# A convolution and routed experts on one core: the experts' matmul operands as scaled pairs of fp16 parts

## The chip, the cores and the metric

One NeuronCore of a Trainium2 chip runs the whole program. The metric is the device time of one execution in microseconds (us), as the median of several runs. The trace of one profiled execution is read beside it; its engines are TensorE (PE, with PEld for its weight loads), VectorE (DVE), ScalarE (ACT), GpSimd (POOL) and SyncE (SP, which issues DMAs).

## What is computed

`x` and `ctx` are 16 x 512 x 1024 in fp32. The reference, cut to what matters:

```
x = x + tanh(g_xattn) * conv_mixer(ctx, ctx, layernorm(x))      # 64 heads of 8, causal convolution of length 1024
z = layernorm(x);  w = z @ W_r + b_r                             # one routing weight per token
top 256 of the 512 tokens of each batch, those above the smallest of them count
h = gelu_tanh(z_top @ W1 + b1)                                   # 1024 -> 4096
y = h @ W2 + b2                                                  # 4096 -> 1024
x = x + tanh(g_ffn) * (scatter_add(w * y) + z where not selected)
```

`conv_mixer` forms the products k_i v_j within a head, convolves each with the head's kernel along the 1024 positions, and contracts with q. 32 blocks of 128 tokens are selected in all (16 batches x 2).

## The kernel before

`build` (line 53) runs three stages, each a block of instruction streams, one per engine, that meet at semaphores. `setup` makes fp16 parts of the convolution's kernels. `conv` (line 156) is the convolution stage, `experts` (line 743) the routed feed-forward stage. The order of each engine's work is written out by hand.

**Convolution.** It has 8 stages of 16 steps, 128 steps in all, step n being one head of one half of the batches. TensorE's step (line 717) has 108 matmuls in fp16, three for each of 36 blocks (high by high, low by high, high by low parts), each a 128 x 128 block of a Toeplitz matrix against 288 columns. They come in four quarters of 18, 24, 30 and 36 matmuls. A quarter's `y_ps` banks are read by VectorE's `quarter` (line 512: L526, L528, L531, L532), and TensorE may start quarter q only when VectorE is done with quarter q - 2. In the third and fourth quarter VectorE also makes the products for the step after next (`products`, line 536: L542, L544), and small operations stand between. ScalarE copies and rounds, GpSimd makes low parts and sums. Steps come in pairs (k = 0, 1), and SyncE's `step` (line 288) issues per pair a row of ctx, a row of x to finish, a row of x to prepare (`load_x`, L269, after ScalarE's `scale_x` of the pair's first step), per step the two Toeplitz parts of the step after next (`kernels`, L276, after the step's last matmul), and the store.

**Experts.** 8 passes, each with four blocks of 128 tokens (512 columns) and 8 groups of 4 tiles of 128 hidden units. Every operand is split into a high and a low part in fp32r (a 4-byte format of TensorE), and every product is three matmuls of 128 x 128 weights against 512 columns. In a group TensorE runs `hidden` four times (L1245, 24 matmuls each: W1 tile by x) and then `down` for 8 output chunks (L1254, 12 matmuls each: h by W2). So a group has 96 + 96 matmuls, and the stage 64 groups, 12288 matmuls. A split is two instructions: ScalarE copies into the high part (L976 for W1, L1013 for W2, L1019 for h, L980 for x) and VectorE subtracts it from the fp32 source to make the low part (L1128, L1174, L1176, L1138). VectorE also adds the output chunks to `acc` (L1191). Tiles of W1 and W2 come by DMA into rings of four. In five of a pass's groups ScalarE and VectorE also route the next pass (`weigh`, `place`) or normalize its rows (L1133), which TensorE then turns (`turn`, L1231).

The code that this leans on:

```
# split_w1 on ScalarE and on VectorE (lines 972 and 1126)
A.activation(w1h[f % 2][:], w1r[f][:], ACT.Copy).then_inc(w1h_ready, 1)
V.tensor_tensor(w1l[f % 2][:], w1r[f][:], w1h[f % 2][:].bitcast(F32), ALU.subtract).then_inc(w1l_ready, 1)
```

**The start of the experts**, for the first pass, has nothing of the matmuls beside it. SyncE's `begin` (line 866) loads two batches of x1 (2 MB each), W_r and b_r to all partitions, the first tiles of W1 and W2, and last b1 by hidden unit (`b1c`, 4096 words of 4 bytes). VectorE's `begin` (line 1140) waits for W_r and b_r, weighs batch 0 and batch 1, splits the first two W1 tiles, and places batch 0 and batch 1, each after GpSimd has sent the weights through HBM (`wall`) to all partitions. Then rows are gathered, normalized, turned and split, and the first matmul starts.

Of the kernel before, what the change touches and what calls it, by code (L numbers as in the profile page):

```python
# [18 lines left out]
ALU = mybir.AluOpType  # L19
# [32 lines left out]
def build(nc, x, ctx, g_xattn, g_ffn, kern, D, W_r, b_r, W1, b1, W2, b2, out):  # L52
# [21 lines left out]
    wall = nc.dram_tensor("wall", [B, S], F32).ap()  # L74
    xr = x.rearrange("b s l -> (b s) l")
# [4 lines left out]
    with top:  # L80
        ident = top.enter_context(nc.sbuf_tensor("ident", [P, P], F32))
        gates = top.enter_context(nc.sbuf_tensor("gates", [P, 4], F32))
        kinv_col = top.enter_context(nc.sbuf_tensor("kinv_col", [P, NG], F32))
        tg_x, tg_f = gates[:, 2:3], gates[:, 3:4]
# [71 lines left out]
def conv(nc, v):  # L156
# [4 lines left out]
    ident, kinv_col, tg_x = v["ident"], v["kinv_col"], v["tg_x"]  # L161
    HLB = HALF * BH
# [14 lines left out]
    with ExitStack() as c:  # L177
# [19 lines left out]
        sc = sb("sc", [P, 12], F32)  # L197
        y_ps = pb("y_ps", [P, YB, BH, YW])
# [16 lines left out]
        sum_step, f_moved = sem("sum_step"), sem("f_moved")  # L215
        block = c.enter_context(nc.Block())
# [45 lines left out]
        def _(sp):  # L262
# [240 lines left out]
        def _(dve):  # L503
# [153 lines left out]
            def step(s, par, u, fin, prep, more):  # L657
# [18 lines left out]

            dve.sem_inc(x1_ready, 1)
# [5 lines left out]
            stages(dve, step, prepare, finish, begin)  # L683

# [58 lines left out]
def experts(nc, v):  # L743
# [9 lines left out]
    x1, wall, outr, tg_f, ident = (v[k] for k in ("x1", "wall", "outr", "tg_f", "ident"))  # L753
    W_r, b_r, W1, b1, W2, b2 = (v[k] for k in ("W_r", "b_r", "W1", "b1", "W2", "b2"))
# [11 lines left out]
    C_TWO, C_SPLIT = 2, RING  # L766
    assert TT == TOK and CH == KT == 2 * TT
    NA, NB = 12, 17
    with ExitStack() as c:
        def sb(n, s, d=F32): return c.enter_context(nc.sbuf_tensor(n, s, d))  # L770
        def sem(n): return c.enter_context(nc.semaphore(n))
        xTh, xTl = (sb(n, [P, KT, NT], F32R) for n in ("xTh", "xTl"))
        hh, hl = (sb(n, [P, FT, NT], F32R) for n in ("hh", "hl"))
# [3 lines left out]
        w1h = [sb(f"w1h{k}", [P, KT, P], F32R) for k in range(2)]  # L777
        w1l = [sb(f"w1l{k}", [P, KT, P], F32R) for k in range(2)]
        w2r = [sb(f"w2r{k}", [P, L]) for k in range(RING)]
        w2h, w2l = (sb(n, [P, FT, L], F32R) for n in ("w2h", "w2l"))  # L780
        b1c = sb("b1c", [P, DFF // P])
        get_row, put_row = sb("get_row", [P, TOK], I32), sb("put_row", [P, TOK], I32)
# [30 lines left out]
        bias_in = sem("bias_in")  # L813
        w1_in, w2_in = [sem(f"w1_in{k}") for k in range(RING)], [sem(f"w2_in{k}") for k in range(RING)]
# [38 lines left out]
        def _(sp):  # L853
# [12 lines left out]
            def begin():  # L866
                for k in range(2):
                    sp.dma_start(x1t[k][:], tiles(x1, k)).then_inc(first_in[k], 16)
# [3 lines left out]
                with nc.allow_non_contiguous_dma("b1 by hidden unit"):  # L872
                    sp.dma_start(b1c[:], b1.rearrange("(c p) -> p c", p=P)).then_inc(bias_in, 16)
# [95 lines left out]
        def _(act):  # L969
            A = nc.scalar  # L970

            def split_w1(F, f):
# [3 lines left out]
                A.activation(w1h[f % 2][:], w1r[f][:], ACT.Copy).then_inc(w1h_ready, 1)  # L976

            def turn_high(p, k):
                act.wait_ge(turned, KT * p + k + 1 + 2)
                A.activation(xTh[:, k, :], t_ps[k % 2][:], ACT.Copy).then_inc(xh_ready, 1)  # L980
# [12 lines left out]
            def begin():  # L993
                for k in range(2):
                    deviations(k)
                split_w1(0, 0)
# [7 lines left out]
            def group(p, g, last, more, weighs=None, places=None):  # L1004
                n = p * GROUPS + g
                for f in range(FT):
# [4 lines left out]
                    if f == 0:  # L1011
                        act.wait_ge(o_done, CH * n + TOK)
                    A.activation(w2h[:, f, :], w2r[f][:], ACT.Copy).then_inc(w2h_ready, 1)  # L1013
# [3 lines left out]
                                 bias=b1c[:, bass.ds(g * FT + f, 1)]).then_inc(gelu_done, 1)  # L1017
                    act.wait_ge(gelu_done, 2 + F + 1)
                    A.activation(hh[:, f, :], hf[f % 2][:], ACT.Copy).then_inc(hh_ready, 1)  # L1019
# [13 lines left out]
        def _(dve):  # L1033
# [102 lines left out]
            def turn_low(p, k):  # L1136
                dve.wait_ge(xh_ready, KT * p + k + 1)
                V.tensor_tensor(xTl[:, k, :], t_ps[k % 2][:], xTh[:, k, :].bitcast(F32), ALU.subtract).then_inc(xl_ready, 1)  # L1138
# [18 lines left out]
            def group(p, g, last, more, weighs=None, places=None):  # L1157
# [11 lines left out]
                for f in range(FT):  # L1169
# [4 lines left out]
                    V.tensor_tensor(w2l[:, f, :], w2r[f][:], w2h[:, f, :].bitcast(F32), ALU.subtract).then_inc(w2l_ready, 1)  # L1174
                    dve.wait_ge(hh_ready, F + 1)
                    V.tensor_tensor(hl[:, f, :], hf[f % 2][:], hh[:, f, :].bitcast(F32), ALU.subtract).then_inc(hl_ready, 1)  # L1176
# [8 lines left out]
                for i in range(CH):  # L1185
# [5 lines left out]
                    V.tensor_tensor(a, a, o_ps[i % TOK][:], ALU.add).then_inc(o_moved, 1)  # L1191
# [124 lines left out]
```

## Time and profile before

| | |
|---|---|
| median of 3 runs | 4977.63 us (4974.52 to 4978.33) |
| the profiled execution's own time | 4978.39 us |
| its span in the trace | 4976.9 us |
| TensorE busy | 4726.3 us, 95% of the span |
| VectorE, ScalarE, GpSimd busy | 2982.9, 1908.7, 1890.6 us |
| granted TensorE clock, mean | 0.982 |
| data moved by DMA | 598.02 MB |

A time is the device's; the span runs from the first to the last instruction of the trace, and 1.5 us lie around it. Busy shares are means over stages with different limits: the convolution takes about the first 1980 us, the experts the rest. A matmul's recorded duration overlaps its neighbours', so the spacing of their starts is what a stream of them costs. A row names the tile written and the tiles read, the shape and the source line.

### The profile page before, as it was taken

The page shows a single profiled execution, that of the slowest core. Times are in us where ns is not written, and L with a number is a line of the kernel's source. Part 1 is how long each engine was busy: PE and PEld are TensorE (multiplying, and loading weights), DVE is VectorE, ACT ScalarE, POOL GpSimd, SP SyncE. Part 2 cuts the span into 40 slices and gives each one's busy share as a digit, 9 for nine tenths or more (in the row PEclk, how much of TensorE's full clock was granted, in tenths as well). Part 3 has the DMA queues.
Part 4 walks back from the last instruction along what each step waited for, and adds up shares of the span by engine and source line. Part 5 has one row for each costly group of instructions (what it writes and reads, how often), then busy time and mean ns, then how long its engine had stood idle before and what let it go on. Part 6 is the DMA issues. An engine that isn't in the chain of part 4 may idle for free.

```text
span 4976.9 us, 84354 instructions
## 1 busy us (share of the span) xinstructions
PE 4726.3 (95%) x28032; PEld 3875.6 (78%) x28032; DVE 2982.9 (60%) x6140; ACT 1908.7 (38%) x3008; POOL 1890.6 (38%) x1442
## 2 busy tenths in 40 slices
PE   3999999999999998199999999999999999999997
PEld 2888888888888876088888888888888888888885
DVE  4777777777777765455455465464564564564433
ACT  4444444444444432133333333333333333332232
POOL 0999999999999997100000000000000000000000
PEclk9999999999999999599999999999999999999998
DMA  2323333333333322645364454454543544652432
GB/s 93 76 72 116 110 103 106 117 105 101 113 110 105 103 80 89 188 137 155 95 148 152 131 144 147 136 126 137 170 122 124 152 120 135 170 144 89 126 101 55
DMA packets 416503, 598.02 MB, mean 120 GB/s; under 512 B 24208, under 2 KB 287376, under 8 KB 416336
## 3 DMA queue, kind: packets, MB, share of 16 engines
q1 hardware_dynamic: 385264, 478.27, 34.4%
q0 software_dynamic: 31072, 117.48, 7.9%
q8 instruction: 109, 1.79, 0.1%
q14 instruction: 58, 0.48, 0.0%
HBM read 511.46 MB, written 84.22 MB: 120 GB/s over the span
## 4 chain that ended last, share of the span: by engine, by line
PE 56%; DMA 1%; DVE 1%; issue 0%; ACT 0%; POOL 0%; DVEq 0%; SPq 0%; POOLq 0%; ACTq 0%
PE h_ps L1245 28%; PE o_ps L1254 28%; PE xt_ps L1231 1%; DMA out_dram<-x1t,put_row 0%; DMA br_all<-in_L_ffn_b_r_dram 0%; DMA wall<-w_col 0%; DVE x1t L1133 0%; DMA x1t<-x,get_row 0%; DVE junk L1060 0%; DVE rst L1047 0%; ACT hf L1016 0%; DVE rst L1048 0%; ACT x1t L989 0%; ACT hh L1019 0%; DMA w_row<-wall 0%
## 5 line engine op out<-in xcount | busy, mean ns | idle before, releaser
L729 PE MATMUL y_ps<-kvh,toep 128*128 128x288 f16 x9216 | 1743.6, 286 | 16.6 <-POOL kvl L359 13.0
L729 PE MATMUL y_ps<-kvl,toep 128*128 128x288 f16 x4608 | 1318.9, 286 | 0.0
L729 PEld LDWEIGHTS y_ps<-kvh,toep 128*128 128x128 f16 x9216 | 902.4, 98 | 239.9 <-issue 13.4
L1245 PE MATMUL h_ps<-xTh,w1h 128*128 128x512 f32 x2048 | 800.1, 391 | 1.7 <-DVE xTl L1138 1.6
L1254 PE MATMUL o_ps<-w2h,hh 128*128 128x512 f32 x2048 | 800.5, 391 | 0.0
L1245 PE MATMUL h_ps<-xTh,w1l 128*128 128x512 f32 x2048 | 798.0, 390 | 0.0
L1245 PE MATMUL h_ps<-xTl,w1h 128*128 128x512 f32 x2048 | 797.8, 390 | 0.0
L1254 PE MATMUL o_ps<-w2h,hl 128*128 128x512 f32 x2048 | 797.4, 389 | 0.0
L1254 PE MATMUL o_ps<-w2l,hh 128*128 128x512 f32 x2048 | 797.0, 389 | 0.0
L1191 DVE TENSOR_TENSOR acc<-acc,o_ps 128x512 f32<-128x512 f32 x512 | 345.8, 685 | 566.6 <-PE o_ps L1254 566.6
L359 POOL TENSOR_TENSOR kvl<-kv,kvh 128x1152 f16<-128x1152 f32 x256 | 603.8, 2380 | 108.8 <-ACT kvh L457 108.5
L365 POOL TENSOR_TENSOR prod<-prod 128x1024 f32<-128x1024 f32 x256 | 604.7, 2362 | 44.8 <-DVE prod L532 44.8
L457 ACT ACTIVATE kvh<-kv 128x1152 f16<-128x1152 f32 x256 | 297.9, 1164 | 701.8 <-PE y_ps L729 505.5
L1176 DVE TENSOR_TENSOR hl<-hf,hh 128x512 fp32r<-128x512 f32 x256 | 177.2, 692 | 645.2 <-ACT hh L1019 645.2
L526 DVE TENSOR_TENSOR prod<-y_ps,qx 128x512 f32<-128x512 f32 x512 | 352.2, 688 | 345.6 <-PE y_ps L729 327.4
L729 PEld LDWEIGHTS y_ps<-kvl,toep 128*128 128x128 f16 x4608 | 451.2, 98 | 109.8
L1013 ACT ACTIVATE w2h<-w2r 128x1024 fp32r<-128x1024 f32 x256 | 268.3, 1048 | 692.4 <-PE o_ps L1254 692.4
L1245 PEld LDWEIGHTS h_ps<-xTh,w1h 128*128 128x128 f32 x2048 | 385.1, 188 | 82.8 <-issue 3.2
L1245 PEld LDWEIGHTS h_ps<-xTh,w1l 128*128 128x128 f32 x2048 | 385.1, 188 | 80.6
L1245 PEld LDWEIGHTS h_ps<-xTl,w1h 128*128 128x128 f32 x2048 | 385.2, 188 | 79.5
L1254 PEld LDWEIGHTS o_ps<-w2h,hl 128*128 128x128 f32 x2048 | 384.4, 188 | 80.0
L1254 PEld LDWEIGHTS o_ps<-w2l,hh 128*128 128x128 f32 x2048 | 384.6, 188 | 78.6
(136 smaller groups left out, 5520.7 us busy)
## 6 DMA issues: line engine op xcount, KB each, us to landing
w1r<-in_L_ffn_W_dram SPq DMA_DIRECT2D x257, 512.0 KB, 7.2
w2r<-in_L_ffn_W_dram SPq DMA_DIRECT2D x257, 512.0 KB, 6.0
toep<-kpad SPq DMA_DIRECT2D x256, 256.0 KB, 3.9
x_row<-in_x_dram SPq DMA_DIRECT2D x66, 512.0 KB, 3.4
c_row<-in_ctx_dram SPq DMA_DIRECT2D x65, 512.0 KB, 5.1
f_row<-in_x_dram SPq DMA_DIRECT2D x65, 512.0 KB, 3.3
out_dram<-x1t POOLq DMA_DIRECT2D x16, 2048.0 KB, 8.2
x<-f_row SPq DMA_DIRECT2D x60, 512.0 KB, 5.3
```

The source lines that it names most:

```text
L359: G.tensor_tensor(kvl[k][:, a], kv[half][:], kvh[k][:, a], ALU.subtract).then_inc(kvl_ready, 1)
L365: G.tensor_tensor(b[:, :, 0:32], b[:, :, 0:32], b[:, :, 32:64], ALU.add).then_inc(sum_step, 1)
L457: A.activation(kvh[k][:, half * HALF:(half + 1) * HALF], kv[half][:], ACT.Copy).then_inc(kvh_ready, 1)
L526: V.tensor_tensor(t[:, :, 0:FULL * HD].rearrange("p a (d i) -> p a d i", d=FULL), yd, slide(qx[k], both, r * QLB), ALU.mult)
L729: ins = T.matmul(y_ps[:, at % YB, :, 0:PAIRS], toep[k][:, tp, d], kvp[k][:, mt], start=(mt == 0 and q == 0), stop=(mt == lt and q == 2))
L1013: A.activation(w2h[:, f, :], w2r[f][:], ACT.Copy).then_inc(w2h_ready, 1)
L1176: V.tensor_tensor(hl[:, f, :], hf[f % 2][:], hh[:, f, :].bitcast(F32), ALU.subtract).then_inc(hl_ready, 1)
L1191: V.tensor_tensor(a, a, o_ps[i % TOK][:], ALU.add).then_inc(o_moved, 1)
L1231: ins = T.transpose(t_ps[k % 2][:, q * P:(q + 1) * P], xg[:, q, k * P:(k + 1) * P], ident[:])
L1245: ins = T.matmul(h_ps[k][:], w[k][:, kt, :], xx[:, kt, :], start=(kt == 0 and j == 0), stop=(kt == KT - 1 and j == 2))
L1254: ins = T.matmul(o_ps[q][:], ha[:, f, q * P:(q + 1) * P], w[:, f, d * 512:(d + 1) * 512], start=(start and f == 0 and j == 0), stop=(stop ...
```

## The change

The operands of the experts' matmuls become fp16 in place of fp32r, still a high and a low part each and still three matmuls a product. fp16 has a narrow range, so each operand is first multiplied by a power of two: a fixed 128 for x, and for W1, W2 and h one that comes from the largest magnitude of W1, W2 and b1. The largest magnitudes of W1 and W2 are found in the convolution stage: at each of its 128 steps SyncE loads one 128th of W1 and of W2 (128 x 256 words each, 256 KB together) and VectorE reduces it, with the maximum so far, into one column (`w_part`, 128 x 2 x 257 words read). At the experts' start the maxima go through HBM to all partitions, and a chain of small operations makes the scales. ScalarE's copies get a scale operand, and VectorE's subtractions (and the adds to `acc`) become `scalar_tensor_tensor`, which multiplies and subtracts (or adds) in one instruction. The load of `b1c` moves to the front of SyncE's `begin`.

Not shown in the cut: `hh`, `hl`, `w1h`, `w1l`, `w2h`, `w2l` change their type like `xTh` and `xTl`; the copies into `w2h`, `hh` and `xTh` get a scale like that into `w1h`, the gelu gets `scale=h_back`, and ScalarE's `begin` waits for `scale_ready` before its two `split_w1`; `w2l`, `hl` and `xTl` are made like `w1l`; and `scales` has nine more operations on 128 x 1 to 128 x 4 words after its reduction, most of them behind a wait for the one before.

The diff, cut to its core:

```
@@ conv, SyncE
+            def weights(n):
+                sp.wait_ge(w_part_read, n + 1)
+                for j, W in enumerate((W1, W2)):
+                    sp.dma_start(w_part[:, j, 1:CHUNK + 1], bass.AP(W.tensor, n * CHUNK, [[PART, P], [1, CHUNK]])).then_inc(w_part_in, 16)
...
                 for k in range(2):
                     n = s * GR + 2 * u + k
+                    weights(n)
                     if more:
                         sp.wait_ge(y_done, C_DONE + NL * n + NL)
                         kernels(n + 2, k)
@@ conv, VectorE, at the end of each step
+                    dve.wait_ge(w_part_in, 32 * n + 32)
+                    dve.wait_ge(w_part_read, n + 1)
+                    V.tensor_reduce(w_part[:, :, 0 if k else CHUNK + 1], w_part[:, :, k:k + CHUNK + 1], AX_X, ALU.max,
+                                    apply_absolute_value=True).then_inc(w_part_read, 1)
...
+            V.memset(w_part[:, :, 0], 0.0).then_inc(w_part_read, 1)
...
+            V.tensor_copy(w_peak[:], w_part[:, :, 0])
@@ experts
-        xTh, xTl = (sb(n, [P, KT, NT], F32R) for n in ("xTh", "xTl"))
+        xTh, xTl = (sb(n, [P, KT, NT], F16) for n in ("xTh", "xTl"))
...
@@ experts, SyncE, begin
+                with nc.allow_non_contiguous_dma("b1 by hidden unit"):
+                    sp.dma_start(b1c[:], b1.rearrange("(c p) -> p c", p=P)).then_inc(bias_in, 16)
                 for k in range(2):
                     sp.dma_start(x1t[k][:], tiles(x1, k)).then_inc(first_in[k], 16)
...
                 load(0, 0)
-                with nc.allow_non_contiguous_dma("b1 by hidden unit"):
-                    sp.dma_start(b1c[:], b1.rearrange("(c p) -> p c", p=P)).then_inc(bias_in, 16)
+                sp.wait_ge(peak_ready, 1)
+                sp.dma_start(peaks, peak[:]).then_inc(peak_out, 16)
+                sp.wait_ge(peak_out, 16)
+                sp.dma_start(peak_all[:], bass.AP(peaks.tensor, 0, [[0, P], [1, 4 * P]])).then_inc(peak_in, 16)
@@ experts, ScalarE
-                A.activation(w1h[f % 2][:], w1r[f][:], ACT.Copy).then_inc(w1h_ready, 1)
+                A.activation(w1h[f % 2][:], w1r[f][:], ACT.Copy, scale=w1_scale).then_inc(w1h_ready, 1)
...
@@ experts, VectorE
-                V.tensor_tensor(w1l[f % 2][:], w1r[f][:], w1h[f % 2][:].bitcast(F32), ALU.subtract).then_inc(w1l_ready, 1)
+                V.scalar_tensor_tensor(w1l[f % 2][:], w1r[f][:], w1_scale, w1h[f % 2][:], ALU.mult,
+                                       ALU.subtract).then_inc(w1l_ready, 1)
...
-                    V.tensor_tensor(a, a, o_ps[i % TOK][:], ALU.add).then_inc(o_moved, 1)
+                    V.scalar_tensor_tensor(a, o_ps[i % TOK][:], o_back, a, ALU.mult, ALU.add).then_inc(o_moved, 1)
+            def largest():
+                V.tensor_copy(peak[:, 0:2], w_peak[:])
+                V.memset(peak[:, 3:4], 0.0)
+                dve.wait_ge(bias_in, 16)
+                V.tensor_reduce(peak[:, 2:3], b1c[:], AX_X, ALU.max, apply_absolute_value=True).then_inc(peak_ready, 1)
+            def scales():
+                dve.wait_ge(peak_in, 16)
+                cs.mark(V.tensor_reduce(peak[:], peak_all[:].rearrange("p q c -> p c q"), AX_X, ALU.max)); cs.sync()
...
+                dve.sem_inc(scale_ready, 1)
             def begin():
...
                 for k in range(2):
                     for i in range(CH + 1):
                         weigh(k, k, i, True)
+                    if k == 0:
+                        largest()
+                scales()
                 split_w1(0, 0)
                 split_w1(1, 1)
```

## Rows read from the trace of the kernel before

**Rows 1.** three stretches: busy us of PE, PEld, DVE, ACT, POOL; clock; DMA; GB/s
```profile
250.00:1900.00 1650.00, 1647.84 (x13585) 1346.02 (x13584) 1248.54 (x3116) 777.19 (x1562) 1555.24 (x1142) 1.00 0.36 103
...
1990.00:2114.00 124.00, 15.37 (x76) 10.74 (x76) 59.30 (x162) 20.32 (x24) 14.60 (x19) 0.51 0.61 191
...
2470.00:4560.00 2090.00, 2085.22 (x9348) 1723.38 (x9347) 1133.78 (x1873) 744.30 (x896) 105.99 (x114) 1.00 0.50 140
```

**Rows 2.** the chain of waits, a piece of the experts: start us, us, what
```profile
2204.18 21.76 PE h_ps L1245 x96
```

**Rows 3.** groups by shape, TensorE, experts and convolution: count, busy us, mean ns
```profile
L1245 PE MATMUL h_ps<-xTh,w1h 128*128 128x512 f32 x2048 | 800.1, 391 | 1.7 <-DVE xTl L1138 1.6
...
L1245 PEld LDWEIGHTS h_ps<-xTh,w1h 128*128 128x128 f32 x2048 | 385.1, 188 | 82.8 <-issue 3.2
...
L729 PEld LDWEIGHTS y_ps<-kvl,toep 128*128 128x128 f16 x4608 | 451.2, 98 | 109.8
```

**Rows 4.** timeline of TensorE, convolution: start us, us, what
```profile
1022.30 0.29 PE L729 MATMUL y_ps<-kvl,toep 128*128 128x288 f16 x1
...
1028.18 0.29 PE L729 MATMUL y_ps<-kvl,toep 128*128 128x288 f16 x1
```

**Rows 5.** groups by shape, VectorE, the whole span
```profile
L556 DVE TENSOR_REDUCE sc<-c_row 128x1 f32<-128x1024 f32 x65 | 79.3, 1220 | 74.4 <-DMA c_row<-in_ctx_dram 74.4
...
L1128 DVE TENSOR_TENSOR w1l<-w1r,w1h 128x1024 fp32r<-128x1024 f32 x257 | 314.4, 1224 | 44.3 <-ACT w1h L976 44.2
...
L1060 DVE SCALAR_TENSOR_TENSOR junk<-x1t,mv,wr_all 128x1024 f32<-128x1024 f32 x64 | 81.8, 1278 | 0.2
...
L1176 DVE TENSOR_TENSOR hl<-hf,hh 128x512 fp32r<-128x512 f32 x256 | 177.2, 692 | 645.2 <-ACT hh L1019 645.2
...
L637 DVE SCALAR_TENSOR_TENSOR f_row<-f_ps,coef,f_row 128x512 f32<-128x512 f32 x120 | 89.9, 749 | 41.9 <-issue 22.3 <-PE f_ps L710 12.2 <-DMA f_row<-in_x_dram 7.4
```

**Rows 6.** timeline of VectorE, convolution, around the ends of two steps
```profile
1028.89 0.28 DVE L544 TENSOR_TENSOR kv<-cx_ps,ctxT 128x128 f32<-128x128 f32 x1
...
1032.44 0.69 DVE L526 TENSOR_TENSOR prod<-y_ps,qx 128x512 f32<-128x512 f32 x1 [1.90 <-PE y_ps L729]
...
1017.46 0.69 DVE L526 TENSOR_TENSOR prod<-y_ps,qx 128x512 f32<-128x512 f32 x1 [1.47 <-PE y_ps L729]
```

**Rows 7.** timeline of SyncE in the same step of the convolution
```profile
1021.36 0.33 SPq L269 DMA_DIRECT2D x_row<-in_x_dram  x1
```

**Rows 8.** the page's DMA issues: count, KB each, median us to landing
```profile
toep<-kpad SPq DMA_DIRECT2D x256, 256.0 KB, 3.9
```

**Rows 9.** the chain of waits at the experts' start
```profile
2018.32 13.24 DMA br_all<-in_L_ffn_b_r_dram
...
2043.69 0.24 DVE w_col L1072
...
2055.99 0.24 DVE w_col L1072
...
2068.59 3.59 DMA w_row<-wall
...
2072.20 0.75 DVE junk L1083 x2
```

**Rows 10.** timeline of VectorE at the experts' start
```profile
2058.54 0.74 DVE L1083 TENSOR_SCALAR_CACHE_REDUCE junk<-w_row,w_col 128x512 f32<-128x512 f32 x1
...
2068.45 0.22 DVE L1121 TENSOR_SCALAR slot_gate<-found,gates 128x2 f32<-128x2 f32 x1
```

**Rows 11.** DMA issues at the experts' start
```profile
b1c<-in_L_ffn_b_dram SPq DMA_DIRECT2D x1, 16.0 KB, 8.6
```

**Rows 12.** DMA packets between 2034 and 2035 us, all queues
```profile
DMA packets 2386, 0.02 MB, mean 18 GB/s; under 512 B 2385, under 2 KB 2385, under 8 KB 2385
```

**Rows 13.** DMA issues of the first 40 us
```profile
kinv_col<-kinv SPq DMA_DIRECT2D x1, 2.0 KB, 2.1
```

**Rows 14.** who TensorE waited for from 2114 to 4942 us
```profile
PE xt_ps L1231 <- DVE x1t L1133: 6.5, 7, 0.9
```

More of the change, by code:

```diff
@@ L161, in conv @@
     ident, kinv_col, tg_x = v["ident"], v["kinv_col"], v["tg_x"]
+    w_peak, W1, W2 = v["w_peak"], v["W1"], v["W2"]
+    PART = W1.shape[0] * W1.shape[1] // P
+    CHUNK = PART // (STAGES * GR)
+    assert W2.shape[0] * W2.shape[1] == PART * P and CHUNK * STAGES * GR == PART
     HLB = HALF * BH
@@ L776, in experts @@
         w1r = [sb(f"w1r{k}", [P, KT, P]) for k in range(RING)]
-        w1h = [sb(f"w1h{k}", [P, KT, P], F32R) for k in range(2)]
-        w1l = [sb(f"w1l{k}", [P, KT, P], F32R) for k in range(2)]
+        w1h = [sb(f"w1h{k}", [P, KT, P], F16) for k in range(2)]
+        w1l = [sb(f"w1l{k}", [P, KT, P], F16) for k in range(2)]
         w2r = [sb(f"w2r{k}", [P, L]) for k in range(RING)]
-        w2h, w2l = (sb(n, [P, FT, L], F32R) for n in ("w2h", "w2l"))
+        w2h, w2l = (sb(n, [P, FT, L], F16) for n in ("w2h", "w2l"))
         b1c = sb("b1c", [P, DFF // P])
+        peak, peak_all = sb("peak", [P, 4]), sb("peak_all", [P, P, 4])
+        power, scale = sb("power", [P, 4]), sb("scale", [P, 5])
+        w1_scale, w2_scale, h_scale, h_back, o_back = (scale[:, k:k + 1] for k in range(5))
         get_row, put_row = sb("get_row", [P, TOK], I32), sb("put_row", [P, TOK], I32)
@@ L995, in begin @@
                     deviations(k)
+                act.wait_ge(scale_ready, 1)
                 split_w1(0, 0)
@@ L1012, in group @@
                         act.wait_ge(o_done, CH * n + TOK)
-                    A.activation(w2h[:, f, :], w2r[f][:], ACT.Copy).then_inc(w2h_ready, 1)
+                    A.activation(w2h[:, f, :], w2r[f][:], ACT.Copy, scale=w2_scale).then_inc(w2h_ready, 1)
                     act.wait_ge(h_done, C_TWO + F + 1)
@@ L1016, in group @@
                     A.activation(hf[f % 2][:], h_ps[f % 2][:], ACT.Gelu_apprx_tanh,
-                                 bias=b1c[:, bass.ds(g * FT + f, 1)]).then_inc(gelu_done, 1)
+                                 bias=b1c[:, bass.ds(g * FT + f, 1)], scale=h_back).then_inc(gelu_done, 1)
                     act.wait_ge(gelu_done, 2 + F + 1)
-                    A.activation(hh[:, f, :], hf[f % 2][:], ACT.Copy).then_inc(hh_ready, 1)
+                    A.activation(hh[:, f, :], hf[f % 2][:], ACT.Copy, scale=h_scale).then_inc(hh_ready, 1)
                 if more or not last:
@@ L1137, in turn_low @@
                 dve.wait_ge(xh_ready, KT * p + k + 1)
-                V.tensor_tensor(xTl[:, k, :], t_ps[k % 2][:], xTh[:, k, :].bitcast(F32), ALU.subtract).then_inc(xl_ready, 1)
+                V.scalar_tensor_tensor(xTl[:, k, :], t_ps[k % 2][:], X_SCALE, xTh[:, k, :], ALU.mult,
+                                       ALU.subtract).then_inc(xl_ready, 1)
+            def largest():
[4 more added lines that the diff above has]
+            def scales():
+                cs = Chain(dve, scale_step)
+                dve.wait_ge(peak_in, 16)
+                cs.mark(V.tensor_reduce(peak[:], peak_all[:].rearrange("p q c -> p c q"), AX_X, ALU.max)); cs.sync()
+                cs.mark(V.tensor_scalar(peak[:], peak[:], TINY, None, ALU.max)); cs.sync()
+                cs.mark(V.tensor_scalar(power[:].bitcast(I32), peak[:].bitcast(I32), EXPONENT, None, ALU.bitwise_and)); cs.sync()
+                cs.mark(V.scalar_tensor_tensor(peak[:, 3:4], power[:, 0:1], float(L), power[:, 2:3], ALU.mult, ALU.add)); cs.sync()
+                cs.mark(V.tensor_scalar(power[:, 2:3].bitcast(I32), peak[:, 3:4].bitcast(I32), EXPONENT, None,
+                                        ALU.bitwise_and)); cs.sync()
+                cs.mark(V.reciprocal(scale[:, 0:3], power[:, 0:3])); cs.sync()
+                cs.mark(V.tensor_scalar(scale[:, 0:2], scale[:, 0:2], W_TOP, None, ALU.mult))
+                cs.mark(V.tensor_scalar(h_scale, h_scale, H_TOP, None, ALU.mult))
+                cs.mark(V.tensor_scalar(h_back, power[:, 0:1], 1.0 / (W_TOP * X_SCALE), None, ALU.mult))
+                cs.mark(V.tensor_scalar(o_back, power[:, 1:2], power[:, 2:3], 1.0 / (W_TOP * H_TOP), ALU.mult, ALU.mult))
+                cs.sync()
+                dve.sem_inc(scale_ready, 1)
             def begin():
```

19 lines of the change are left out of this document (15 added, 4 removed).

## The prediction

> **What bounds the kernel now.** I began with the busy time by stretches [rows 1], since a mean over the span mixes stages. In the convolution TensorE is busy for 1647.84 of 1650 us, in the experts for 2085.22 of 2090 us, and the granted clock is 1.00 in both, the 2.4 GHz level. Between them, at the experts' start, lie 124 us in which it does 15.37 us of work. So the time is made of three parts: two in which only the pace of TensorE's own stream counts, and a short one in which a chain of other engines and DMAs does.
>
> Next the chain of waits says what a piece of the experts costs: 96 matmuls of 512 columns take 21.76 us [rows 2], 226.67 ns each, 544 cycles at 2.4 GHz for 512 columns, an excess of 32. The groups by shape show 2048 such matmuls in one of six groups [rows 3], 12288 in all, or 2785 us. Their recorded mean of 391 ns overlaps its neighbours and is no cost. Then the timeline shows what an fp16 stream costs here: from 1022.30 to 1028.18 us there are 16 triples, so 48 matmuls of 288 columns in 5.88 us [rows 4], 122.5 ns each, 294 cycles, an excess of 6. The weight loads differ too: 188 ns for 128 x 128 in the experts, 98 ns in fp16 [rows 3]. Both are shorter than a matmul's turn, yet only the longer kind goes with an excess of 32.
>
> Last, the waits of TensorE in the experts: the largest entry is 6.5 us in seven waits for normalized rows [rows 14]. Nothing else can be won there but the pace.
>
> **The change, part by part.**
>
> *Matmuls.* I add the fp16 excess of 6 cycles to 512 columns: 518 cycles, 215.83 ns. Saved are 226.67 - 215.83 = 10.83 ns, times 12288: **133.1 us**. No row shows 512 columns in fp16. If the excess grows with the columns, it is 512/288 x 122.5 = 217.8 ns and 109 us; with none at all, 213.3 ns and 164 us. Both are ends of the range. I take the constant, as something paid per instruction, because the two excesses stand 6 to 32 and the only difference visible beside the width is the operand's type and its weight load.
>
> *ScalarE's and VectorE's splits.* In the experts VectorE is busy 1133.78 of 2090 us [rows 1], so a group of 43.5 us holds 19.9 us without VectorE work. One `scalar_tensor_tensor` costs 1278 ns where the subtraction of the same size costs 1224, and 749 ns at 512 words against 692 [rows 5]. Per group that is 4 x (0.054 + 0.054 + 0.057) + 8 x 0.06, about 1.1 us, under a cover that shrinks by 2.1 us with the matmuls. So it costs nothing inside the groups; without the cover it would be 64 x 1.1 = 70 us. It does count where TensorE already waits: at seven pass changes `turn` waits up to 0.9 us behind the last `hl` [rows 14]. There TensorE comes 9 x 0.011 = 0.1 us earlier and `hl` 0.06 us later: 7 x 0.16 = **1.1 us**. The same 0.06 us stands once in the last add: **0.1 us**. ScalarE, with 744.30 of 2090 us, hides its scale operands.
>
> The row for such an operation with two fp32 operands in SBUF, 1278 ns for 1024 words [rows 5], is a full-rate time. The Trainium skill's page "Vector Engine (DVE) Microarchitecture Reference", section "Points that are easy to get wrong", says that scalar_tensor_tensor with two non-bf16 SBUF sources runs at half throughput. The trace disagrees with it; by that rule the splits would take about 1.2 us longer at 1024 words and 0.7 us at 512, which adds 2 x 1.2 at the start and 7 x 0.7 at the pass changes, so the sum would be 4858 us rather than 4850.
>
> *Largest magnitudes in the convolution.* VectorE gets 128 reductions of 514 words. Between 0.28 us for 128 words [rows 6] and 1.22 us for 1024 [rows 5], that is 0.69 us each, 88 us of VectorE work. It stands at a step's end, before the next step's first `quarter`. VectorE then idles before the second quarter, for 1.90 us after one kind of step and 1.47 after the other [rows 6], until TensorE gives it that quarter. TensorE's third quarter needs the first one's reading, which ends with that idle time, so a delay of 0.69 us stays inside it. Cost: **0**; uncovered, 88 us. For the last 16 steps, which have no preparation and are less even, I allow 5 us in the range.
>
> The wait on SyncE: in even steps the chunk's loads stand behind `load_x`, issued at 1021.36 us [rows 7], and VectorE reaches the reduction at 1029.17 [rows 6]. The Toeplitz parts, 256 KB each as the chunk's two loads are together, land in 3.9 us [rows 8]; so it lies ready about 3 us early. Behind it on SyncE wait only `kernels`, which must wait for the end of the step anyway. In odd steps the chunk waits for the reduction of the step before, 0.7 us into the step. The DMA share of 0.36 [rows 1] leaves room for 33 MB more.
>
> *The experts' start.* Here every term is on the path. (a) VectorE's first work waits for `br_all`, 13.24 us after its issue [rows 9], and `b1c` now goes ahead of all of that on the same queue. Its 4096 words drain at 2385 packets a us [rows 12], 1.7 us; it landed in 8.6 us [rows 11], but behind a 512 KB tile. I take 3.0 us, near the drain, with some start-up of the transfers behind it; both ends stay in the range. (b) `largest` puts three small operations between batch 0 and batch 1; at 0.24 us for a small one [rows 9], 0.6 us. (c) The maxima leave at 2043.93 + 0.6, when batch 0 is weighed [rows 9]; a small write of 2.1 us [rows 13], a spread of 3.6 us to all partitions [rows 9] and the issues end near 2051 us (all plus the 3.0), before batch 1 is done at 2056.8. So `scales` doesn't wait. (d) `scales` is one reduction of 512 words, 0.69 us, and nine small operations at 0.2: 2.5 us. Then ScalarE's first split, which now waits for it, about 1.1 us, and VectorE's two, 2.6 us. So placing batch 0 begins 6.2 us after batch 1 is weighed, where it began 2.3 after (2058.54 against 2056.23) [rows 9, 10]. It takes until 2068.67, 10.1 us, and ends 16.3 us after; placing batch 1 could begin 16.0 us after (2072.20), when its weights come back [rows 9]. So 0.3 us shows. SyncE's loads of tiles 1 to 3 now stand behind the maxima's round trip, with 60 us before their use. Together 3.0 + 0.6 + 0.3 = **3.9 us**, between 2 and 12.
>
> *Sum.* The profiled execution took 4978.4 us, 0.8 above the median. 4978.4 - 133.1 + 1.1 + 0.1 + 3.9 = **4850 us**.
>
> **Rivals.**
>
> *The excess belongs to the width.* If 32 cycles in 512 come with 512 columns, whatever the type, fp16 saves nothing and only the additions stay: 4978.4 + 5.1 = 4983.5 us, no change. For it: no fp16 row of that width. Against it: 288 columns would then carry 18 cycles, and carry 6. Chance 0.03.
>
> *The reductions show.* If VectorE's idle time before the second quarter is not the slack that it seems, for instance because TensorE is held by the first quarter's reading, up to 88 us come back: 4938 us. Against it: VectorE's idle is ended by TensorE in the rows [rows 6]. Chance 0.06.
>
> *Slower: chunks land late.* Place: VectorE's wait at the end of even steps. There is slack until 1029.17 + 1.90 - 0.69 = 1030.4, 8.7 us after the issue near 1021.7. Each us beyond costs 64 us over the 64 pairs. From 10.9 us on (2.2 x 64 = 141 us) the kernel is slower than before; at 12 us it is 64 x 3.3 = 211 us, 5061 us. For it: rows of 1 KB, and a queue shared with five other loads. Against it: 3.9 us for the same bytes. Chance 0.02.
>
> **How the numbers follow.** The forecast has 0.89. Its own spread is the excess of the fp16 matmul (4874 us if proportional, 4820 with none, which I let in by half) and the start (2 to 12 us): 4836 to 4878 us, which already holds more than 8 in 10. A measurement of this kernel tells about 0.2%, 10 us, from no change. Faster by more: 0.89 + 0.06 = 0.95; within: 0.03; slower: 0.02.
>
> **What would show it.** In the chain of waits, 96 matmuls should take 20.72 us; 20.9 says proportional, 21.76 the first rival. LDWEIGHTS of the experts should be 98 ns. In the convolution, the second quarter's idle time should shrink to 1.2 and 0.8 us with TensorE still the releaser; a DMA as releaser of the reduction, or a convolution that ends more than 5 us later, says that one of the other rivals holds. The experts' first matmul should start about 4 us later after the stage's begin, with `b1c` as the larger part. I am wrong if TensorE shows new waits inside the groups.

## The result, and the profile after

The changed kernel takes **4857.01 us** (median of 4 runs, 4855.44 to 4858.67) where the kernel before takes 4977.23 (4974.52 to 4978.33): a ratio of 0.9759, 95% interval 0.9742 to 0.9776. The forecast was 4850 us. The profiled execution took 4855.44 us, with a span of 4853.9 us against 4976.9 before: 123.0 us less.

I split that span at the same three places as the kernel before, by the first DMA of the experts' `begin`, the first hidden matmul and the end of the last one.

| stretch | before, us | after, us | difference |
| --- | --- | --- | --- |
| start to the experts' `begin` | 2016.79 | 2016.35 | -0.4 |
| `begin` to the first hidden matmul | 97.30 | 108.06 | +10.8 |
| first hidden matmul to the last matmul's end | 2828.1 | 2694.6 | -133.5 |
| the rest (last sums, stores) | 34.7 | 34.9 | +0.2 |

So the main part gave what was forecast, and the experts' start cost about three times what was forecast.

The chain of waits of the kernel after, in the middle of the experts (start us, us, what), answers to [rows 2]: a piece of 96 matmuls now takes 20.72 us.

```profile
2483.60 20.72 PE o_ps L1322 x96
2504.32 20.72 PE h_ps L1313 x96
```

That is 215.83 ns each, 518 cycles at 2.4 GHz, an excess of 6 over 512 columns, the same 6 that the 288-column matmuls of the convolution carry [rows 4]. The experts' LDWEIGHTS stand at 98 ns, and the splits on VectorE take 1280 to 1282 and 751 ns, where `w1l` and `hl` took 1224 and 692 [rows 5]. In the kernel after's groups of TensorE and (by shape) of VectorE, the columns are: line, engine, operation, names, shapes, count, busy us, mean ns, idle before and what ended it.

```profile
L1313 PE MATMUL h_ps<-xTh,w1h 128*128 128x512 f16 x2048 | 776.2, 379 | 4.1 <-DVE w1l L1164 1.6 <-DVE xTl L1175 1.6 <-issue 0.7
...
L1313 PEld LDWEIGHTS h_ps<-xTh,w1h 128*128 128x128 f16 x2048 | 200.3, 98 | 249.1 <-issue 10.7
```

```profile
L1164 DVE SCALAR_TENSOR_TENSOR w1l<-w1r,scale,w1h 128x1024 f16<-128x1024 f32 x257 | 329.4, 1282 | 50.5 <-ACT w1h L1011 50.5
L1240 DVE SCALAR_TENSOR_TENSOR w2l<-w2r,scale,w2h 128x1024 f16<-128x1024 f32 x256 | 327.7, 1280 | 24.3 <-ACT w2h L1049 13.9 <-issue 4.7 <-DVE slot_gate L1157 3.9
...
L1243 DVE SCALAR_TENSOR_TENSOR hl<-hf,scale,hh 128x512 f16<-128x512 f32 x256 | 192.4, 751 | 536.9 <-ACT hh L1055 536.9
...
L688 DVE TENSOR_REDUCE w_part<-w_part 128x2 f32<-128x514 f32 x128 | 86.7, 677 | 0.0
```

The last row is the convolution's added work: 128 reductions of 0.68 us, 87 us of VectorE, none of which waited for a chunk (idle before: 0.0).

The busy time by stretches (columns as in [rows 1]) shows them: in 1650 us of the convolution VectorE is 65 us busier than before, and TensorE is busy for the same 1647.8.

```profile
250.00:1900.00 1650.00, 1647.80 (x13584) 1345.92 (x13582) 1313.39 (x3230) 777.29 (x1562) 1554.78 (x1141) 1.00 0.42 121
1990.00:2124.00 134.00, 16.35 (x76) 11.51 (x76) 62.05 (x176) 20.34 (x24) 14.24 (x19) 0.51 0.58 177
2470.00:4560.00 2090.00, 2080.52 (x9807) 954.38 (x9805) 1232.62 (x1929) 846.87 (x940) 118.44 (x118) 1.00 0.52 146
```

VectorE's timeline after two steps' ends, the ones of [rows 6], has the reduction of one step and the idle time that it eats:

```profile
1014.07 0.68 DVE L688 TENSOR_REDUCE w_part<-w_part 128x2 f32<-128x514 f32 x1
...
1016.96 0.69 DVE L541 TENSOR_TENSOR prod<-y_ps,qx 128x512 f32<-128x512 f32 x1 [0.84 <-PE y_ps L751]
...
1031.94 0.69 DVE L541 TENSOR_TENSOR prod<-y_ps,qx 128x512 f32<-128x512 f32 x1 [1.31 <-PE y_ps L751]
```

Idle were 1.47 and 1.90 us [rows 6]; now 0.84 and 1.31, still ended by TensorE.

The start of the experts looks different. The chain of waits of the kernel after there, and the page of DMA issues from 2016 to 2080 us (out<-in, queue, count, KB each, median us to landing):

```profile
2046.92 11.19 DMA wall<-w_col
...
2059.38 14.63 DMA wall<-w_col
...
2074.62 7.56 DMA w_row<-wall
2082.20 0.75 DVE junk L1119 x2
...
2124.41 5.37 PE h_ps L1313 x24
```

```profile
peak_all<-peaks SPq DMA_DIRECT2D x1, 256.0 KB, 14.5
wall<-w_col POOLq DMA_DIRECT2D x2, 2.0 KB, 12.9
b1c<-in_L_ffn_b_dram SPq DMA_DIRECT2D x1, 16.0 KB, 4.2
...
peaks<-peak SPq DMA_DIRECT2D x1, 2.0 KB, 1.4
```

`wall` carries the 512 gates of a batch, four bytes at a time, to HBM; `w_row` brings them to all partitions. For batch 1 the two took 11.13 us (from 2056.85 on in the trace of before) and 3.59 us [rows 9], and now take 14.63 and 7.56. VectorE's and SyncE's timelines say what stands beside them. VectorE waits 3.88 us for the maxima, and SyncE issues the tile loads of tiles 1 to 3, which it had issued from 2029.05 us on before the change, only from 2048.47 to 2063.41:

```profile
2062.55 1.05 DVE L1189 TENSOR_REDUCE peak<-peak_all 128x4 f32<-128x512 f32 x1 [3.88 <-DMA peak_all<-peaks]
```

```profile
2047.92 0.32 SPq L908 DMA_DIRECT2D peak_all<-peaks  x1
2048.47 0.38 SPq L889 DMA_DIRECT2D w1r<-in_L_ffn_W_dram  x1
...
2063.41 3.40 SPq L891 DMA_DIRECT2D w2r<-in_L_ffn_W_dram  x1
```

The +10.8 us come apart along this chain. From `begin` to VectorE's first work 14.85 us became 17.57: +2.7, `b1c` at the queue's front. Most of it is SyncE's issuing: 0.43 us for `b1c` itself, and 2.40 in place of 0.38 us for the first load of x1 behind it (chain of waits, before and after); `br_all` then lands in 13.52 us, where it took 13.24 [rows 9].

```profile
2016.79 0.38 SPq L868
```

```profile
2016.78 2.40 SPq L901
```

From there to the end of weighing batch 1, 24.59 became 24.75: +0.2, `largest`. From there to placing batch 1 (2056.23 to 2072.20 before, 2058.67 to 2082.20 after), 15.97 became 23.53: **+7.6**. From there to the first matmul: +0.3.

### The profile page after: what moved, and what is told of

Its sections match the earlier page's. It is cut to its first block, busy times and chain, and to the rows that moved or that the text cites. A ratio compares the mean times of both kernels' runs of the same rounds, so it can differ in the third digit from the quotient of the medians.

```text
span 4853.9 us, 85450 instructions
## 1 busy us (share of the span) xinstructions
PE 4588.8 (95%) x28032; PEld 2773.5 (57%) x28032; DVE 3125.8 (64%) x6283; ACT 1998.7 (41%) x3008; POOL 1898.0 (39%) x1442
## 4 chain that ended last, share of the span: by engine, by line
PE 54%; DMA 2%; DVE 1%; ACT 1%; issue 0%; POOL 0%; SPq 0%; DVEq 0%; ACTq 0%; POOLq 0%
PE o_ps L1322 27%; PE h_ps L1313 27%; PE xt_ps L1299 1%; DMA wall<-w_col 1%; DMA out_dram<-x1t,put_row 0%; DMA br_all<-in_L_ffn_b_r_dram 0%; ACT hf L1052 0%; DVE w1l L1164 0%; ACT L1052 0%; DVE x1t L1170 0%; ACT w1h L1011 0%; DMA x1t<-x,get_row 0%; DMA w_row<-wall 0%; ACT hh L1055 0%; ACT x1t L1024 0%
## 5 line engine op out<-in xcount | busy, mean ns | idle before, releaser
L1313 PE MATMUL h_ps<-xTh,w1h 128*128 128x512 f16 x2048 | 776.2, 379 | 4.1 <-DVE w1l L1164 1.6
L1322 PE MATMUL o_ps<-w2h,hh 128*128 128x512 f16 x2048 | 776.2, 379 | 0.0
L1322 PE MATMUL o_ps<-w2l,hh 128*128 128x512 f16 x2048 | 776.2, 379 | 0.0
L1322 PE MATMUL o_ps<-w2h,hl 128*128 128x512 f16 x2048 | 776.2, 379 | 0.0
L1313 PE MATMUL h_ps<-xTh,w1l 128*128 128x512 f16 x2048 | 776.2, 379 | 0.0
L1313 PE MATMUL h_ps<-xTl,w1h 128*128 128x512 f16 x2048 | 776.2, 379 | 0.0
L1259 DVE SCALAR_TENSOR_TENSOR acc<-o_ps,scale,acc 128x512 f32<-128x512 f32 x512 | 368.6, 746 | 472.2 <-PE o_ps L1322 472.2
L1049 ACT ACTIVATE w2h<-w2r,scale 128x1024 f16<-128x1024 f32 x256 | 290.8, 1136 | 636.6 <-PE o_ps L1322 636.6
L1164 DVE SCALAR_TENSOR_TENSOR w1l<-w1r,scale,w1h 128x1024 f16<-128x1024 f32 x257 | 329.4, 1282 | 50.5 <-ACT w1h L1011 50.5
L1240 DVE SCALAR_TENSOR_TENSOR w2l<-w2r,scale,w2h 128x1024 f16<-128x1024 f32 x256 | 327.7, 1280 | 24.3 <-ACT w2h L1049 13.9
```

The lines of the kernel that those rows point to most:

```text
L1049: A.activation(w2h[:, f, :], w2r[f][:], ACT.Copy, scale=w2_scale).then_inc(w2h_ready, 1)
L1164: V.scalar_tensor_tensor(w1l[f % 2][:], w1r[f][:], w1_scale, w1h[f % 2][:], ALU.mult, ALU.subtract).then_inc(w1l_ready, 1)
L1240: V.scalar_tensor_tensor(w2l[:, f, :], w2r[f][:], w2_scale, w2h[:, f, :], ALU.mult, ALU.subtract).then_inc(w2l_ready, 1)
L1259: V.scalar_tensor_tensor(a, o_ps[i % TOK][:], o_back, a, ALU.mult, ALU.add).then_inc(o_moved, 1)
L1313: ins = T.matmul(h_ps[k][:], w[k][:, kt, :], xx[:, kt, :], start=(kt == 0 and j == 0), stop=(kt == KT - 1 and j == 2))
L1322: ins = T.matmul(o_ps[q][:], ha[:, f, q * P:(q + 1) * P], w[:, f, d * 512:(d + 1) * 512], start=(start and f == 0 and j == 0), stop=(stop ...
```

## The experiments

The runs below were taken on chips on which the kernel before takes 4973.52, 4973.81 and 4974.02 us, so that about 3.5 us separate their times from those above; the ratios take that out. The ratios of the versions with scales overlap in their intervals. What tells these apart is the start in their traces, one for each; two traces of the changed kernel give 108.06 and 108.5 us there. Theory: the pace comes from the fp16 operands alone, the reductions hide in VectorE's idle time, and the loss is the traffic of the exchange and the loads moved behind it. Rivals stand in each expectation.

**The types alone.** The kernel before, with fp16 in place of fp32r and nothing else: no scaling, no maxima.

```
-  xTh, xTl = (sb(n, [P, KT, NT], F32R) for n in ("xTh", "xTl"))
+  xTh, xTl = (sb(n, [P, KT, NT], F16) for n in ("xTh", "xTl"))
   (likewise hh, hl, w1h, w1l, w2h, w2l)
```

> The kernel before with only the types of the experts' high and low parts changed to fp16: no scales, no search for magnitudes, no exchange, b1c where it was (small low parts lose bits). Theory (an fp16 matmul of 512 columns costs 215.8 ns against 226.7, and the rest of the change costs about 13 us at the experts' start less 2 to 3 us of a better clock there): 96 matmuls take 20.72 us in the chain, the first experts' matmul starts near 2114 us as before, and the time is 4977 - 133 = 4844 us, give or take 3. Rival (the scaled form is needed for the pace, for instance because ScalarE's and VectorE's other forms matter): other than 20.72 us. Rival (start costs nothing, the missing 7 us lie elsewhere): 4857 us as in the changed kernel.

Measured: 4839.33 us (4838.05 to 4839.57), ratio 0.973 (0.9714 to 0.9746), 134.2 us less than before. 96 matmuls take 20.72 us (chain of waits), and `begin` to the first matmul 96.8 us, as before the change.

```profile
2469.92 20.72 PE o_ps L1254 x96
```

The saving is the type's, and this kernel is what the changed one could reach if scaling cost nothing.

**Fewer weight columns.** What in the operand's type makes the pace? One candidate is the longer weight load. In the kernel before, 22 of the 24 hidden matmuls of a tile load and use only 64 of the 128 weight columns, so half of the hidden units are left unfinished.

```
-  ins = T.matmul(h_ps[k][:], w[k][:, kt, :], xx[:, kt, :], ...
+  m = P if (kt, j) in ((0, 0), (KT - 1, 2)) else P // 2
+  ins = T.matmul(h_ps[k][0:m, :], w[k][:, kt, 0:m], xx[:, kt, :], ...
```

> The kernel before (fp32r operands), with 22 of the 24 matmuls of each hidden tile loading only 64 of the 128 weight columns (half of the hidden units are left unfinished). It asks where the 32 cycles over 512 columns come from that an fp32r matmul has and an fp16 one (6) has not. Theory (from the weight load, which takes 188 ns in the 4-byte type and 98 ns in fp16): half as many weight columns halve the excess, so 96 hidden matmuls take about 21.2 us instead of 21.76, and the kernel wins about 40 us. Rival (from streaming 4-byte columns): 21.76 us and no gain.

Measured: 4993.16 us (one run). Groups of PEld, and two pieces of the chain of waits:

```profile
L1246 PEld LDWEIGHTS h_ps<-xTl,w1h 128*64 128x64 f32 x2048 | 275.3, 134 | 179.7 <-issue 0.4
```

```profile
2491.59 21.77 PE o_ps L1255 x96
2513.36 22.06 PE h_ps L1246 x96
```

The weight loads fell from 188 to 134 ns and the matmuls became slower, 229.8 ns against 226.7. So the number of weight columns doesn't set the pace. The 32 cycles of excess go with the fp32r operands; by which way is left open.

**Five reductions a step.** Is the idle time before the second quarter really the slack that covers the reductions? Four more of them per step, into a spare tile:

```
+  for spare in range(4):
+      V.tensor_reduce(w_spare[:, spare], w_part[:, :, k:k + CHUNK + 1], AX_X, ALU.max, ...)
```

> The changed kernel with five reductions a step instead of one (four into a spare tile). In the changed kernel one reduction took 0.59 us out of VectorE's idle time before the second quarter (1.46 to 0.87, 1.90 to 1.31 us). Theory (the cover is that idle time, and TensorE's turns of 0.44 us behind it; beyond that every us is on the path): five take 2.95 us, which is 1.05 and 0.61 us beyond idle time and turns, so the convolution gets 60 to 130 us longer. Rival (VectorE's time shows from the first reduction on): 4 x 0.59 x 128 = 300 us longer, and the one reduction costs 75 us now. Rival (VectorE catches up in the later quarters, the slack is wider): under 20 us longer.

Measured: 5006.92 us (one run), 151.5 us more in the span than the changed kernel's. Groups of TensorE:

```profile
L755 PE MATMUL y_ps<-kvh,toep 128*128 128x288 f16 x9216 | 1749.3, 287 | 149.0 <-DVE prod L548 135.9 <-POOL kvl L375 13.0
```

TensorE now waits 135.9 us for VectorE's `prod`, where it waited 3.6 us in the changed kernel. VectorE's added work is 128 x 2.46 = 315 us; about half of it shows, 1.2 us a step. So the slack is real and finite: one reduction of 0.68 us is inside it, five are not. The size came out above the 60 to 130 us that I expected; no run says why.

**The exchange on ScalarE's queue.** The write and the spread of the maxima go from SyncE's queue to ScalarE's, so that nothing holds back the tile loads.

```
-  sp.wait_ge(peak_ready, 1); sp.dma_start(peaks, peak[:]); sp.wait_ge(peak_out, 16); sp.dma_start(peak_all[:], ...)
+  act.wait_ge(peak_ready, 1); act.dma_start(peaks, peak[:]); act.wait_ge(peak_out, 16); act.dma_start(peak_all[:], ...)
```

> The changed kernel, with the two DMAs of the maxima's exchange issued by ScalarE instead of SyncE, so that the loads of tiles 1 to 3 are no longer held behind it. Theory (those loads, moved 20 us later, share the DMA engines with the second round trip of the weights through HBM, which took 14.6 + 7.6 us against 11.1 + 3.6): the round trip is back near 11 + 4 us, placing of batch 1 starts about 7 us earlier (2075 instead of 2082.2) if the spread of the maxima is as fast as the weights' (3.6 us), and only 3.4 us earlier (2078.8, then held by placing batch 0) if it still takes 12 to 14 us. Time 4850 to 4854 us. Rival (the second round trip is slow because of the exchange itself, not the tile loads): it stays near 14.6 + 7.6 us and the time at 4857 us.

Measured: 4849.44 us (4848.03 to 4851.77), ratio 0.9749 (0.9733 to 0.9766). `begin` to the first matmul is 104.0 us, 4.0 less than in the changed kernel. Batch 1's gates take 11.1 us to HBM (DMA issues, first below) and 4.5 us from there again, nearly their old time, but the chain of waits now goes through the maxima:

```profile
wall<-w_col POOLq DMA_DIRECT2D x1, 2.0 KB, 11.1
```

```profile
2045.39 1.43 DMA peaks<-peak
2046.84 13.31 DMA peak_all<-peaks
```

So the moved loads are what lengthened the gates' way: of 7.5 us it gives back 6.6. Only 4.0 of them reach the first matmul, since a second wait, the spread of the maxima, now comes last. It takes 13.3 us even with no tile load ahead of it on its queue, so the queue isn't what makes it slow.

**The biases back in their place.** `b1c` is loaded behind the first tiles again.

```
   (SyncE's begin: the line sp.dma_start(b1c[:], ...) moves from the front to behind the first two tile loads)
```

> The changed kernel, with the load of b1c back behind the first tile loads in SyncE's begin. Theory (b1c at the queue's front delays the first rows by 2.7 us): VectorE's first work of the experts starts 2.7 us earlier against the stage's begin, 2031.2 instead of 2033.9 us, and the time is 4854 us, if b1c lands before batch 0 is weighed. Rival (b1c then arrives too late for the search over b1 and holds batch 1): VectorE waits for b1c behind batch 0, and nothing or less is won.

Measured: 4848.40 us (4846.48 to 4851.76), ratio 0.9749 (0.9733 to 0.9765); first matmul 103.0 us after `begin`, 5.1 less than in the changed kernel. VectorE starts 14.8 us after `begin` again, so the 2.7 us are the bias's. The other 2.4 us came from the gates' way, 12.70 and 6.92 us in place of 14.63 and 7.56. That part wasn't expected, and its reason stays open: the gates' write begins 10.8 us after the first held tile load is issued (2055.68 against 2044.86), as in the changed kernel (10.9).

**GpSimd's first write held back.** Why does a spread of 256 KB take 14 us? The gates of batch 0 are written at the same time. Here GpSimd waits for the scales before it sends them.

```
+  pool.wait_ge(scale_ready, 1)      (ahead of the first wall write)
```

> The changed kernel, with GpSimd's first write of the routing weights to HBM (wall) held until the scales are made, so that it no longer runs beside the spread of the maxima, which took 14.5 us in the changed kernel where the weights' spread of the same size took 3.6 us in the kernel before. Theory (the word-wise write to wall, about 10 us, holds up what else the DMA engines have): the spread of the maxima now lands in 3 to 5 us, the scales are made about 9 us earlier, and the kernel as a whole is a few us slower, since wall comes later. Rival (the spread is slow by itself, 128 reads of the same 2 KB written in 16-byte pieces): 12 to 15 us again.

Measured: 4858.10 us (one run), and the spread lands in 5.3 us; VectorE no longer waits for it.

```profile
peak_all<-peaks SPq DMA_DIRECT2D x1, 256.0 KB, 5.3
```

The DMA traffic while the spread is under way, first of the changed kernel (2049 to 2058 us), then of this one (2047 to 2052 us):

```profile
DMA packets 35, 0.07 MB, mean 8 GB/s; under 512 B 0, under 2 KB 0, under 8 KB 35
```

```profile
DMA packets 810, 0.60 MB, mean 121 GB/s; under 512 B 16, under 2 KB 682, under 8 KB 810
```

Beside the gates' write 35 packets of 2 KB moved in 9 us, with the tile loads already issued behind them on the same queue; without it 810 packets in 5 us. So the gates' write holds up the spread, and with it what stands behind it. By itself the write of batch 0's gates takes 8.3 to 9.3 us (kernel before, the types alone and the next two versions). It does not stop every transfer: when this run sends its first gates, from 2060.38 us on, the load of one W1 tile runs beside them, and 561 packets move in 9 us (2060.5 to 2069.5). That load landed in 12.7 us, where the median of those before it was 8.3.

```profile
DMA packets 561, 0.28 MB, mean 31 GB/s; under 512 B 37, under 2 KB 558, under 8 KB 561
```

Whether it is the single words that hold the spread, or another property of this write, no run separates. The hold costs this kernel its own time (first matmul 113.4 us after `begin`), so it is no remedy.

**The exchange first.** `b1c` is loaded in the convolution, and VectorE makes the maxima and the scales before it weighs anything, over ScalarE's queue.

```
   (b1c's load: experts' begin -> convolution's start;  peaks, peak_all: SyncE -> ScalarE)
+  largest(); scales()               (VectorE's begin, ahead of the first weigh)
-  if k == 0: largest()
-  scales()
```

> The changed kernel with the start mended: b1c is loaded at the start of the convolution, the search over b1, the exchange and the scales come first on VectorE, in the time in which it waits for the first rows anyway, and ScalarE issues the exchange's two DMAs. Theory (the start's 10 us are b1c at the queue's front, the scales behind a slow exchange, and the tile loads that are held by it): the first experts' matmul comes 97 to 99 us after the stage's begin, as in the kernel before, and the time is that of the types alone, 4839 to 4843 us where the kernel before takes 4973.5. Rival (small operations and the exchange cost the same wherever they stand, or the exchange beside the loads of the first rows delays these): 4848 us or more.

The changed kernel ran again beside it, as a control:

> The changed kernel itself, as the control of this call's runs. 4853 to 4857 us; on a chip where the kernel before takes 4973.5 us it should be near 4853 us. Theory of the start: first experts' matmul 108 us after the stage's begin, against 97.3 in the kernel before.

The control took 4852.40 us (4850.04 to 4854.87), ratio 0.9755 (0.9742 to 0.9768), with the first matmul 108.5 us after `begin`. The exchange first took 4846.94 us (4843.32 to 4847.71), ratio 0.9742 (0.9728 to 0.9755), first matmul 100.9 us after `begin`: between the two expectations. The exchange now competes with the 4 MB of the first rows, and its chain ends behind theirs:

```profile
2016.76 6.72 DMA peaks<-peak
2023.49 6.95 DMA peak_all<-peaks
2033.20 0.69 DVE rst L1082
```

Two small transfers of 1.4 and 5.3 us took 6.7 and 7.0 beside large ones; 3.5 us of them show.

**The exchange in the convolution.** So it should stand where neither the gates nor the first rows are under way: at the convolution's end, where VectorE finishes the last rows.

```
   (b1c's load: experts' begin -> convolution's start)
+  pool: wait_ge(peak_ready, 1); dma_start(peaks, peak[:]); wait_ge(peak_out, 16); dma_start(peak_all, ...)   (behind GpSimd's stages)
+  stages(dve, step, prepare, finish, begin, largest); scales()                      (VectorE of the convolution)
-  largest(), scales() and their DMAs in the experts
```

> The changed kernel with the whole exchange and the scales moved out of the experts' start into the convolution's end: the biases by hidden unit are loaded at the convolution's start, the two DMAs of the exchange are GpSimd's, which is done with its products by then, and VectorE takes the lane maxima ahead of the last rows' finish and makes the scales behind it (the spread lands in the tile that held the chunks). The experts' queues are then as before the change. Theory (nothing but the place of the exchange costs the lost time at the experts' start): the exchange of some 10 to 16 us is half hidden beside the last rows' finish, and begin to first hidden matmul falls from 108 us back to 97 (96 to 99); what shows of the exchange, at most 4 us, moves the begin itself later. In all 4839 to 4845 on a chip where the kernel before takes 4973.7. Rival (the exchange costs its time wherever it stands, because the convolution's end is as much on the path as the experts' start): the begin moves from 2015 to 2022 or more and the time stays at 4847 or above.

Measured: **4842.48 us** (4840.98 to 4843.73), ratio 0.9735 (0.9721 to 0.9748), the best of the versions with scales and within 3.2 us of the types alone. VectorE's timeline at the convolution's end and the chain of waits at the experts' start:

```profile
2007.05 1.05 DVE L725 TENSOR_REDUCE peak<-w_part 128x4 f32<-128x512 f32 x1 [0.31 <-DVE x_row L669]
...
2009.33 0.20 DVE L735 TENSOR_SCALAR scale<-power 128x1 f32<-128x1 f32 x1
```

```profile
2054.05 9.90 DMA wall<-w_col
...
2064.56 3.97 DMA w_row<-wall
...
2110.52 7.08 PE h_ps L1311 x24
```

VectorE's first operation of the scales was held up by its own last row, not by the DMA, so the maxima were back by then: the spread, into the tile `w_part`, was issued at 1969.39 us and landed in 3.5 us. The scales end at 2009.5 us, and `begin` comes at 2014.04, where the traces of the other six runs that measure the start have 2014.8 to 2015.5. From there to the first matmul it is 96.5 us. The exchange costs nothing at this place, and the rival, that it costs its time anywhere, falls. What is left against the types alone lies behind the first matmul, 2730.0 us to the end of the span against 2724.5: 2.1 of it in the first 96 matmuls (23.0 us against 20.96, granted clock 0.92 against 1.00) and 2.7 in TensorE's waits.

## Why the prediction was right, and where it was off

**Matmuls: right.** 20.72 us for 96 were forecast and measured; 128 such pieces at 1.04 us less are 133.1 us. The choice between a constant excess and one that grows with the columns (20.9) is settled, and the first rival is out: fp16 carries 6 cycles at 512 columns as at 288. That the weight load is the reason, which I had only hinted at, got no support from the run with half the columns. The Trainium skill's page "TensorE: Matmul & The Clock Gate" states two things of this pace: by the section "Wait — 56ns, not 53.3ns?" 512 columns at 2.4 GHz take 215.7 ns from start to start, and the trace agrees (215.83); by the section "Back-to-back issue gap" a stream of weight loads and matmuls of that size takes about 131 ns each, and the trace (215.83) disagrees.

**Splits: right inside the groups, small at the pass changes.** The operation takes 1280 to 1282 ns where I took 1278, and 751 where I took 749. The Trainium skill's page "Vector Engine (DVE) Microarchitecture Reference", section "Points that are easy to get wrong", read as half of the subtraction's rate, would have made the 1024-word form about twice 1224 ns, and the trace, with 1280, disagrees with it. That the sum by that rule, 4858 us, lies next to the measured 4857 is chance: the splits took their short time, and what is missing lies at the experts' start. TensorE's waits in the experts grew from 8.1 us to 12.8: for rows `x1t` from 6.5 to 8.9, and new 1.6 for `w1l` in seven waits and 0.7 for issue. That is 4.7 us where 1.1 were forecast.

```profile
PE xt_ps L1299 <- DVE x1t L1170: 8.9, 7, 1.3
...
PE h_ps L1313 <- DVE w1l L1164: 1.6, 7, 0.2
```

The sentence that failed here is "ScalarE [...] hides its scale operands". At a pass change the last `hf` and `hh` of ScalarE stand on the path to `x1t`. The chain of waits, before and then after, shows them 0.09 us longer each:

```profile
2444.29 0.70 ACT hf L1016
...
2445.01 0.64 ACT hh L1019
```

```profile
2436.23 0.79 ACT hf L1052
...
2437.04 0.73 ACT hh L1055
```

These 0.18 us and the 0.16 forecast make the 0.34 us by which each of the seven waits for `x1t` grew; with the types alone, without scales, they grew by 0.1 (7.2 us in all). This growth of the waits was paid back in part by something that wasn't in the sum: the first 96 hidden matmuls took 21.30 us against 24.82, and 2.5 of the 3.5 us are more than the pace explains. The granted clock of that stretch was 1.00, the 2.4 GHz level, and 0.88 before; in the stretch ahead of it, where TensorE did 15 to 16 us of work in 124 to 134 us, it was 0.51 in both kernels. Busy time by stretches, of the kernel after:

```profile
2124.40:2145.70 21.30, 21.05 (x97) 9.42 (x98) 10.98 (x10) 13.52 (x15) 0.75 (x2) 1.00 0.98 345
```

In the best version the clock is below full there again (7.08 us for 24 matmuls against 5.37), so I don't count it as the change's. The pace's 133.1 us, less 4.7 and with these 2.5, make 130.9; the other 2.6 of the measured 133.5 us have no account here. That the stretch came so near the 131.9 forecast is in part luck.

**Reductions in the convolution: right.** Forecast were idle times of 1.2 and 0.8 us with TensorE still the releaser; 1.31 and 0.84 are there. The five-fold run shows what the second rival would have looked like. The chunks landed in 2.8 us, in place of the 3.9 that I borrowed (DMA issues of the profile's page), and nobody waited for them: the slower rival is out.

```profile
w_part<-in_L_ffn_W_dram SPq DMA_DIRECT2D x256, 128.0 KB, 2.8
```

**The experts' start: the term that was mis-sized**, 3.9 us forecast and 10.8 measured. (a) was near in size, 2.7 for 3.0, but not by the drain that I reckoned with: 2.4 of it are SyncE's issuing. (b) was 0.2 for 0.6. The step that failed is the sentence "SyncE's loads of tiles 1 to 3 now stand behind the maxima's round trip, with 60 us before their use". I asked when these loads are needed and costed them at nothing; I didn't ask what they would run beside at their new time. They moved from 2029 to 2048 us and onto the second batch's gates: 7.5 us on the path, of which the gates' way gave back 6.6 when the exchange left SyncE's queue. The second fault is in (c), "a spread of 3.6 us": the row was right for a spread by itself, but at its new place the gates' write runs, and it took 14.5 us. "So `scales` doesn't wait" was therefore wrong too (3.88 us); that hid behind the first fault, and kept 2.6 of those 6.6 us as soon as the first was mended. In (d) the reduction of the spread took 1.05 us for 0.69, behind the same wait. Both faults together stay in the range of 2 to 12 us that the term had. With 10.8 in place of 3.9 the sum would have been 4857.

## What to carry to other kernels

When a transfer is moved, its due time is half of the question; the other half is what it will run beside, and the ones to look for are not only the big ones: here a write of 2 KB held up a spread of 256 KB. Where TensorE's stream is the bound, fp16 in place of fp32r is worth 26 cycles per matmul of 512 columns, and splits with scales cost nothing inside the groups, where VectorE and ScalarE idle beside it, and about 0.4 us at each pass change, where TensorE waits for them (2.7 us over seven, the best version against the types alone). A round trip through HBM for a few maxima belongs where nothing waits for it and no such write runs beside it, found by looking along the trace for such a place rather than by shortening it where it stands.

## What was not expected of the hardware

GpSimd's write of 2 KB to HBM in 512 single words takes 8.3 to 9.3 us to land with next to nothing beside it (the maxima, 2 KB in 128 pieces, take 1.4 from SyncE's queue). While it is under way a 256 KB spread crawls, 35 packets in 9 us, and takes 13 to 14.5 us in place of 5.3; the load of a W1 tile is only slowed, 12.7 us in place of 8.3. In fp32r, loading 64 weight columns in place of 128 shortens LDWEIGHTS from 188 to 134 ns and yet lengthens the matmul's turn from 226.7 to 229.8 ns.
